# Value products of a last attention stage with the probabilities as the stationary side

## The diff under test

The sides of the value product are exchanged. The transposed probabilities of a head are the stationary side; 18 columns move: 8 text values, 8 image values, and the two masks of the segments, whose products are the two sums. The output then has tokens on the partitions, and 20 x 18 columns. ScalarE copies it to SBUF, VectorE inverts 40 columns, GpSimd multiplies and adds the two segments, TensorE transposes the 160 columns (128 and 32), ScalarE copies them, and the output product has two groups of rows (128 and 32). The last item is worked on in two parts: heads 0 to 15 as the other items, and heads 16 to 19, which VectorE multiplies and adds from PSUM. The spreading products, their 0/1 matrix and the summing blocks are gone.

```diff
+VW = 2 * D1 + 2
+FIRST_HEADS = P // D1
+OPARTS = [(b, 0, H1) for b in range(B - 1)] + [(B - 1, 0, FIRST_HEADS), (B - 1, FIRST_HEADS, H1)]
+LAST = len(OPARTS) - 1
...
 # TensorE, a window
                     for h in range(QH):
-                        z = (g * QH + h) * 32
-                        mm(o1[b % 2][32 * h:32 * h + 32, k * N:(k + 1) * N], vx[b % 2][:, z:z + 32],
-                           pT[:, w % 2, h * N:(h + 1) * N], g == 0, first == GROUP_W - 1)
-                    for h in range(QH):
-                        last = mm(sums1[b % 2][32 * h:32 * h + 32, :], sum_cols[:, g * 32:g * 32 + 32],
-                                  pT[:, w % 2, h * N:(h + 1) * N], False, g == Q1 - 1)
+                        last = mm(o_bank(b, g * QH)[:, g * QH + h, :], pT[:, w % 2, h * N:(h + 1) * N], vx[b % 2][:, g * QH + h, :],
+                                  True, True)
                     last.then_inc(av1_full, 1)
-                b, at = divmod(s - (Q1 - 1) - LAG1_V - 1, Q1)
-                if at == 0 and 0 <= b < B:
-                    pe.wait_ge(r1_done, b + 1)
...
-                    for k in range(OGROUPS):
...
-                            last = mm(r1[:, k * N:(k + 1) * N], spread[:, k, :], rden1, True, True)
...
                 b, at = divmod(s - (Q1 - 1) - LAG1_V - 3, Q1)
-                if at == 0 and 0 <= b < B:
...
-                        last = mm(y1, oT1[:, b % 2, k, :], wo3[:, k, :], k == 0, k == OGROUPS - 1)
-                    last.then_inc(y1_full, 1)
+                if at == 0 and 0 <= b < B - 1:
+                    turned(b)
+                b, at = divmod(s - (Q1 - 1) - LAG1_V - 4, Q1)
+                if at == 0 and 0 <= b < B - 1:
+                    y1_product(b)
+            for i in (LAST - 1, LAST):
+                turned(i)
+                y1_product(i)
...
+            def turned(i):
...
+                if h0 == 0:
+                    last = nc.tensor.transpose(oT_main, o_sum[:, 0:P], ident[:, :])
+                if h1 == H1:
+                    last = nc.tensor.transpose(oT_rest(b), o_sum[:, P:C], ident[:, :])
+                last.then_inc(oT1_full, 1)
+
+            def y1_product(i):
...
+                if h0 == 0:
+                    mm(y1, oT1[:, b % 2, 0, :], wo3[:, 0, :], True, False)
+                if h1 == H1:
+                    mm(y1, oT1[0:CR, b % 2, 1, :], wo3[0:CR, 1, :], False, True).then_inc(y1_full, 1)
...
 # GpSimd
-                        pool.memset(vz[:, :], 0.0).then_inc(vx_zero, 1)
...
+            def divided(i):
+
+                b, h0, h1 = OPARTS[i]
+                pool.wait_ge(r1_done, i + 1)
+                pool.tensor_tensor(o_scaled[:, h0:h1, :, :],
+                                   o_raw[:, h0:h1, 0:2 * D1].rearrange("p h (s d) -> p h s d", s=2),
+                                   rden1[:, h0:h1, :].unsqueeze(3).broadcast_to([P, h1 - h0, 2, D1]), ALU.mult).then_inc(o_mul, 1)
...
+                pool.tensor_tensor(o_sum[:, h0 * D1:h1 * D1].rearrange("p (h d) -> p h d", d=D1), o_scaled[:, h0:h1, 0, :],
+                                   o_scaled[:, h0:h1, 1, :], ALU.add).then_inc(o_added, 1)
...
 # ScalarE
+            def attended_copy(i):
...
+                nc.scalar.activation(o_raw[:, h0:h1, :], o_bank(b, h0)[:, h0:h1, :], ACT.Copy).then_inc(o_copied, 1)
...
 # VectorE
-                nc.vector.reciprocal(rden1, sums1[b % 2]).then_inc(r1_done, 1)
...
+                nc.vector.reciprocal(rden1[:, h0:h1, :], sums[:, h0:h1, 2 * D1:VW]).then_inc(r1_done, 1)
...
+            sums_inverted(LAST)
+            divided(LAST)
+            result(B - 1)
```

More of the change, by code:

```diff
@@ L47 @@
 SEGS = [(0, TEXT), (TEXT, N)]
-GROUP_W = 2
-OGROUPS = -(-Q1 // GROUP_W)
+VW = 2 * D1 + 2
+FIRST_HEADS = P // D1
+OPARTS = [(b, 0, H1) for b in range(B - 1)] + [(B - 1, 0, FIRST_HEADS), (B - 1, FIRST_HEADS, H1)]
+LAST = len(OPARTS) - 1
 LAG_T, LAG_O = 3, 4
@@ L138, in v_slot, with build @@
     return (a + c) % 2
-def build(nc, x_d, ctx_d, weights_d, rests_d, wo1, wo2, w2, b1_cols, rows, l1_kv, l1_wq, l1_wo, ident_d, mask_d, spread_d, out_d):
+def build(nc, x_d, ctx_d, weights_d, rests_d, wo1, wo2, w2, b1_cols, rows, l1_kv, l1_wq, l1_wo, ident_d, mask_d, out_d):
     es = ExitStack()
@@ L166, in build @@
         ident = sb("ident", [P, P])
-        mask = sb("mask", [P, QH + 2 + Q1 * 32])
-        spread = sb("spread", [P, OGROUPS, P])
+        mask = sb("mask", [P, QH + 2])
         minus_half, eps_t = sb("minus_half", [P, B]), sb("eps_t", [P, B])
@@ L171, in build @@
         zero = warm[:, 0:1]
-        head_mask, seg_mask, sum_cols = mask[:, 0:QH], mask[:, QH:QH + 2], mask[:, QH + 2:QH + 2 + Q1 * 32]
+        head_mask, seg_mask = mask[:, 0:QH], mask[:, QH:QH + 2]
         xc = sb("xc", [P, B, C])
@@ L220, in build @@
         wo3_at = 2 * KC * T + W1 * N
-        wo3 = staging[:, wo3_at:wo3_at + OGROUPS * C].rearrange("p (k n) -> p k n", n=C)
-        vx = [vz[:, i * H1 * 32:(i + 1) * H1 * 32] for i in range(2)]
+        wo3 = staging[:, wo3_at:wo3_at + 2 * C].rearrange("p (k n) -> p k n", n=C)
+        vx = [vz[:, i * H1 * VW:(i + 1) * H1 * VW].rearrange("p (h r) -> p h r", r=VW) for i in range(2)]
         kbd = [split[name][i][:, k * T:(k + 1) * T] for name in ("k1", "v1") for i in range(2) for k in range(2)]
@@ L229, in build @@
         xTr = staging[0:CR, T:2 * T]
-        oT1 = v_flat[:, 0:2 * OGROUPS * N].rearrange("p (b k n) -> p b k n", b=2, k=OGROUPS)
-        rden1 = v_flat[:, 2 * OGROUPS * N:2 * OGROUPS * N + N]
-        o_raw = v_flat[:, 2 * OGROUPS * N + N:2 * OGROUPS * N + N + OGROUPS * N]
+        oT1 = v_flat[:, 0:2 * 2 * N].rearrange("p (b k n) -> p b k n", b=2, k=2)
+        o_raw = v_flat[:, 4 * N:4 * N + H1 * VW].rearrange("p (h r) -> p h r", r=VW)
+        scaled_at = 4 * N + H1 * VW
+        o_scaled = v_flat[:, scaled_at:scaled_at + 2 * C].rearrange("p (h s d) -> p h s d", s=2, d=D1)
+        o_sum = v_flat[:, scaled_at + 2 * C:scaled_at + 3 * C]
+        rden1 = v_flat[:, scaled_at + 3 * C:scaled_at + 3 * C + 2 * H1].rearrange("p (h s) -> p h s", s=2)
         pA, pB, pS0, pS1, pT_, pO, pY0, pY1 = (es.enter_context(nc.psum_tensor(n, [P, 512], F32)) for n in
@@ L243, in build, with o_bank, oT_rest @@
         y1 = pA[:, 0:C]
[L245 to L248, removed]
+        o1 = [bank[:, 0:H1 * VW].rearrange("p (h r) -> p h r", r=VW) for bank in (pO, pY1)]
+        def o_bank(b, h0):
+            return o1[b % 2 if (b, h0) != (B - 1, FIRST_HEADS) else (b - 1) % 2]
+        oT_main = pA[:, 2 * P:2 * P + N]
+        def oT_rest(b):
+            return pA[0:CR, 2 * P + N:2 * P + 2 * N] if b < B - 1 else pB[0:CR, 0:N]
         def yout(b):
@@ L272, in build @@
             sem(n) for n in ("q_full", "qhi_done", "q_split", "qT_full", "qT1_done"))
-        s1_full, mx1_done, sub1_done, e1_done, t1_full, t1_done, av1_full, r1_done, r1_full, o_copied, o1_done, vx_zero = (
+        s1_full, mx1_done, sub1_done, e1_done, t1_full, t1_done, av1_full, r1_done, o_copied, o_mul, o_added = (
             sem(n) for n in ("s1_full", "mx1_done", "sub1_done", "e1_done", "t1_full", "t1_done", "av1_full", "r1_done",
-                             "r1_full", "o_copied", "o1_done", "vx_zero"))
+                             "o_copied", "o_mul", "o_added"))
+        oT1_full, oT1_done, vx_sums, last_mul, last_added = (
+            sem(n) for n in ("oT1_full", "oT1_done", "vx_sums", "last_mul", "last_added"))
         y1_full, x3_done, wo3_in = sem("y1_full"), sem("x3_done"), sem("wo3_in")
@@ L328, in _ @@
                     sp_eng.dma_start(mask[:, :], mask_d).then_inc(const_in, 16)
-                    sp_eng.dma_start(spread[:, :, :], spread_d).then_inc(const_in, 16)
                     sp_eng.dma_start(b1c[:, :], b1_cols).then_inc(const_in, 16)
@@ L338, in _ @@
                 sp_eng.wait_ge(lo_done[k], len(range(k, len(CHUNKS), SLOTS)))
-            sp_eng.dma_start(wo3, l1_wo.rearrange("k p n -> p k n")).then_inc(wo3_in, 16)
+            sp_eng.dma_start(wo3[:, 0, :], l1_wo[0:P]).then_inc(wo3_in, 16)
+            sp_eng.dma_start(wo3[0:CR, 1, :], l1_wo[P:C]).then_inc(wo3_in, 16)
             sp_eng.wait_ge(y_full, 2)
@@ L420, in _ @@
                         pool.wait_ge(cT_full, KC)
-                        pool.memset(vz[:, :], 0.0).then_inc(vx_zero, 1)
+                        pool.wait_ge(const_in, 16 * 2)
+                        for i in range(2):
+                            last = pool.tensor_tensor(vx[i][:, :, 2 * D1:VW], seg_mask.unsqueeze(1).broadcast_to([P, H1, 2]),
+                                                      zero.unsqueeze(2).broadcast_to([P, H1, 2]), ALU.add)
+                        last.then_inc(vx_sums, 1)
                 if a == 0:
@@ L441, in value_parts @@
             def value_parts(b):
-                pool.wait_ge(vx_zero, 1)
                 if b >= 2:
                     pool.wait_ge(av1_full, Q1 * (b - 1))
[L446 to L454, removed]
-                last.then_inc(v1_done, 1)
```

(163 more changed lines are left out.)

## The program it belongs to

```python
q = _split_heads(hidden_states @ Wq.T, H)            # 20 heads, D = 8
k, v = _split_heads(text @ Wk.T, H), _split_heads(text @ Wv.T, H)
out_text = _merge_heads(_attend(q, k, v, sm_scale))
k_ip, v_ip = _split_heads(ip @ Wk_ip.T, H), _split_heads(ip @ Wv_ip.T, H)
out_ip = _merge_heads(_attend(q, k_ip, v_ip, sm_scale))
out = (out_text + IP_SCALE * out_ip) @ Wo.T + bo     # IP_SCALE = 1.0
return out + residual
```

## Baseline

| | |
|---|---|
| median of 3 runs | 261.92 us (261.48 to 263.08) |
| the profiled execution's own time | 262.83 us |
| its span (slowest core, core 4) | 261.0 us |
| spans of all cores | 255.4 to 261.0 us |
| busy, whole span: PE, DVE, ACT, POOL | 240.0, 151.8, 143.0, 128.6 us |
| busy from 222.0 to 240.0 us: PE, DVE, ACT, POOL | 17.29, 15.76, 13.21, 11.21 us |
| busy from 240.0 to 254.4 us: PE, DVE, ACT, POOL | 14.37, 11.27, 10.37, 1.16 us |
| granted clock of TensorE in both stretches | 1.00 |

### One profiled run, no edit

The page is one execution under the profiler, slowest core; times in us unless marked ns, Lnnn a source line. Parts: engine busy times, 40 slices in busy tenths (PEclk is TensorE's granted clock), DMA queues, the critical chain, the costliest instruction groups (busy, mean ns, idle before and its releaser), DMA issues.

```text
span 261.0 us, 5557 instructions; the slowest of 8 cores (255.4 to 261.0 us)
## 1 busy us (share of the span) xinstructions
PE 240.0 (92%) x2006; PEld 195.3 (75%) x2006; DVE 151.8 (58%) x348; ACT 143.0 (55%) x488; POOL 128.6 (49%) x142
## 2 busy tenths in 40 slices
PE   5589978999999989988999999999979998899994
PEld 5357757778888868866788888877759886677773
DVE  0724676665555984725655555453294248799863
ACT  1555654655655653446856666354434537776760
POOL 0367828358783775404633663433452985773000
PEclk9956997999999999999999999999999999999999
DMA  7889898063330000300100000000000000000000
GB/s 69 208 184 247 185 288 267 8 182 89 89 90 2 3 0 0 116 0 1 39 3 3 0 3 0 4 0 0 3 16 1 3 0 0 3 3 15 3 16 25
DMA packets 11147, 14.11 MB, mean 54 GB/s; under 512 B 1008, under 2 KB 7920, under 8 KB 11120
## 3 DMA queue, kind: packets, MB, share of 16 engines
q1 hardware_dynamic: 10832, 13.53, 19.6%
q10 hardware_dynamic: 288, 0.23, 1.5%
HBM read 13.43 MB, written 0.33 MB: 53 GB/s over the span
## 4 chain that ended last, share of the span: by engine, by line
PE 69%; DVE 10%; DMA 8%; ACT 5%; POOL 4%; issue 2%; SPq 0%; DVEq 0%; POOLq 0%
PE pA L665 15%; PE pB L665 13%; PE pY L665 12%; PE pS L665 10%; PE pO L665 7%; PE pT_ L743 6%; DMA row<-in_rows 6%; ACT prob L527 3%; DMA xc<-in_x 3%; PE pY L971 2%; DVE nmx L1089 2%; PE pT_ L971 1%; DVE prob L1049 1%; DVE oT L1109 1%; POOL prob L388 1%
## 5 line engine op out<-in xcount | busy, mean ns | idle before, releaser
L527 ACT ACTIVATE prob<-pS,nmx 128x128 f32<-128x128 f32 x160 | 56.3, 379 | 27.6 <-DVE nmx L1089 27.6
L388 POOL TENSOR_TENSOR prob<-prob,rden 128x512 f32<-128x512 f32 x40 | 40.9, 1044 | 51.3 <-DVE rden L1098 51.1
L1089 DVE TENSOR_REDUCE nmx<-pS 128x4 f32<-128x512 f32 x40 | 25.7, 685 | 33.1 <-PE pS L665 33.1
L518 ACT ACTIVATE pT<-pT_ 128x512 f32<-128x512 f32 x29 | 17.6, 607 | 33.1 <-PE pT_ L743 33.0
L527 ACT ACTIVATION_READ_ACCUMULATOR prob<-pS,nmx 128x1 f32 x160 | 34.8, 217 | 0.0
L743 PE MATMUL pT_<-ident,prob 128*128 128x128 f32 x160 | 24.7, 277 | 3.6 <-POOL prob L388 2.2
L1083 DVE COPY kT<-pB 128x512 f32<-128x512 f32 x20 | 13.8, 690 | 21.9 <-PE pB L665 21.9
L665 PE MATMUL pS<-kT,qT 64*128 64x128 f32 x320 | 24.2, 292 | 1.6 <-ACT prob L527 1.3
L743 PEld LDWEIGHTS pT_<-ident,prob 128*128 128x128 f32 x160 | 19.1, 141 | 8.0 <-issue 3.3
L665 PEld LDWEIGHTS pS<-kT,qT 64*128 64x128 f32 x320 | 20.3, 194 | 6.2 <-issue 5.8
L665 PE MATMUL pO<-pT,V 128*64 128x128 f32 x320 | 21.9, 279 | 0.7 <-ACT pT L518 0.7
(11 more groups left out here) (243 smaller groups left out, 564.2 us busy)
## 6 DMA issues: line engine op xcount, KB each, us to landing
staging<-in_k SPq DMA_DIRECT2D x5, 320.0 KB, 10.2
staging<-in_v SPq DMA_DIRECT2D x4, 320.0 KB, 5.0
staging<-in_q SPq DMA_DIRECT2D x3, 320.0 KB, 3.0
strA<-in_wo SPq DMA_DIRECT2D x1, 800.0 KB, 11.7
strB<-in_wo SPq DMA_DIRECT2D x1, 800.0 KB, 10.5
staging<-in_q_rest SPq DMA_DIRECT2D x3, 240.0 KB, 4.6
row<-in_rows SPq DMA_DIRECT2D x1, 640.0 KB, 14.5
staging<-in_w SPq DMA_DIRECT2D x2, 320.0 KB, 3.1
```

The costliest lines, as they stand in the source:

```text
L388: pool.tensor_tensor(v, v, rden[:, u % 2, hh, :].unsqueeze(2).broadcast_to([P, B, N]), ALU.mult).then_inc(norm_done, 1)
L518: nc.scalar.activation(pT[:, hh, :], pT_[:, :], ACT.Copy).then_inc(t_done, 1)
L527: last = nc.scalar.activation(prob[:, u % 2, hh, b * N:(b + 1) * N], pS[hh][:, b * N:(b + 1) * N], ACT.Exp, bias=nmx[:, u % 2, hh, b:b + 1 ...
L1089: nc.vector.tensor_reduce(nmx[:, u % 2, hh, :], pS[hh][:, :].rearrange("p (b n) -> p b n", b=B), AX.X, ALU.max, negate=True).then_inc(m_do ...
```

## Forecast, written ahead of the run

TensorE was taken to bound the last stage, with VectorE only a little behind. Windows +5.6, batches -3.3 and end -0.5 gave +1.8 us, or +4.0 with dearer passes; likeliest +2.5, 264.4 us, range 258.5 to 268.5.

## Measured

Run time went up by 8.0%.

| | before | after |
|---|---|---|
| median time | 261.75 us (261.48 to 263.08, 4 runs) | 285.31 us (281.25 to 290.29, 4 runs) |
| ratio, 95% interval | | 1.0803 (1.0747 to 1.0858) |
| span of the profiled execution's slowest core | 261.0 us | 282.6 us (core 5) |
| granted clock over the span, by core | 0.974 to 1.000 | 0.887 to 0.924 |
| start of the first value product to start of the last addition (L1233, after L1296) | 35.9 us on each core | 55.3 to 55.7 us on seven cores, 64.8 us on core 5 |

The account below looks back on a forecast made before the run.

Parts of the forecast that it names:

- TensorE bounds the stage, and its losses count at once: Last stage from its second window on: TensorE runs almost without a gap, so its loss counts at once, its saving soon.
- A pass is paced by its 128-column load, estimated at 0.105 us, and eight take 0.85 us: Value products in the windows: 0.28 us more each, +5.6 us over 20 windows, or +7.8 if load and product don't fully overlap.
- The sum goes by durations at full clock: Whole kernel: terms priced from the earlier kernel's rows, 5.6 - 3.3 - 0.5 = +1.8 us, or +4.0 with the dearer pass.
- Spreading and a third of the output product are removed, -3.3 us: Three batches inside the loop: spreading 0.94 us and output product 1.10 to 0.73 us, against 0.22 us of new transposes.
- The division is hidden by two windows of slack: Three batches inside the loop: division moves to ScalarE and GpSimd and should be hidden; no time was charged for it.
- The end gains 0.5 us: After the last value product: reciprocal of 128 columns becomes one of 8; first 16 heads' chain, about 2.5 us, largely hidden.
- The other side: loads as cheap as the transposes': Value products: 140 ns loads, about 0.06 us a pass, 0.48 us a window, kernel 256.5 us; faster by over 1%: 0.20.

## Review

### Why the prediction was wrong

The main cause of the result is TensorE's clock. The exchanged value products took 0.80 us of a window's 1.57 us while streaming only 18 columns each behind 128-column loads, and the granted clock fell from 2.4 to 1.2 GHz on all eight cores. It then stayed down to the end of the stage; on the slowest core TensorE was busy for 48.00 of 48 us of this. A window took 2.98 us there. With 126 columns moved and nothing else changed in the stage, the clock stayed at 1.00 through the loop and the kernel took 266.1 us in place of 282.9: the clock cost about 17 us of the 21 that the change lost.

What set off the fall is known less well. In the changed kernel, in a version with 18 columns in the first ten windows and 126 in the others, and in one whose score product was given twice, the clock fell on all eight cores, and each of these 24 falls came in or within 3 us behind a wait of TensorE of 0.59 to 0.85 us. Core 4 of the changed kernel ran the same windows for 10 us without a gap at full clock, then waited 0.85 us, and its clock fell 2.7 us later. With 72 and 126 columns waits of up to 0.84 us left the clock up through the loop. So the narrow products were needed for the loss; whether they bring the clock down without a wait isn't shown.

Point by point:

- *TensorE bounds the stage, and its losses count at once.* Right. In the changed kernel nearly all of the chain in the loop is TensorE's.
- *A pass is paced by its 128-column load, estimated at 0.105 us, and eight take 0.85 us.* Borne out, though no run varied the load alone: 0.80 us at full clock, and 18, 72 and 126 moving columns gave the same 1.57 us a window. The comparison was too dear: the window grew by 0.13 us and not by 0.28, or 2.6 us for 20 windows in place of 5.6, since the neighbouring products changed their share too (scores 0.33 us in place of 0.43).
- *The sum goes by durations at full clock.* This is the step that failed. The rows of the kernel before all stood at clock 1.00, and the prediction carried that clock over to a stream of another kind. It saw that "only 18 columns move" and used it for the pace alone. Had the sum been taken at half clock, with 2.98 us a window, 20 windows would have shown some 31 us more, before the savings.
- *Spreading and a third of the output product are removed, -3.3 us.* Wrong in size and sign: it became some +2 us. Before, two value products with an item's spreading products between them start 2.11 us apart, and two with an output product between them 2.26 us, in windows of 1.44: 0.67 + 0.82 = 1.49 us an item. With 126 columns at full clock the same two gaps, with the two new transposes in place of the spreading products, are 2.41 and 2.85 us, in windows of 1.57: 0.84 + 1.28 = 2.12 us, 0.35 us of it a wait. The new output product's four passes, two of them with only 32 rows, took 1.00 us in the timeline beside 1.08 us for the old six, so the third of the passes that was dropped saved 0.08 us and not 0.37.

The kernel before, its chain, and the output product in its timeline:

```profile
240.99 0.57 PE pO L665 x16
...
243.10 0.57 PE pO L665 x16
...
244.54 0.57 PE pO L665 x16
...
246.80 0.57 PE pO L665 x16
```

```profile
245.04 1.08 PE L665 MATMUL pA<-staging,V 128*128 128x160 f32 x6
```

The changed kernel with 126 columns moved, TensorE's timeline:

```profile
246.15 1.05 PE L720 MATMUL pO<-vz,pT 128*128 128x126 f32 x8
247.56 0.33 PE L1016 MATMUL pA<-ident,V 128*128 128x128 f32 x1 [0.35 <-POOL V L482]
...
248.56 1.05 PE L720 MATMUL pO<-vz,pT 128*128 128x126 f32 x8
249.70 1.00 PE L720 MATMUL pA<-staging,V 128*128 128x160 f32 x4
...
251.41 1.05 PE L720 MATMUL pO<-vz,pT 128*128 128x126 f32 x8
```

- *The division is hidden by two windows of slack.* Wrong. The chain of copy, reciprocal, two GpSimd operations and transpose kept TensorE waiting for GpSimd 4 times, 2.2 us in all, in the kernel with 126 columns. It is a cost, and not the cause by itself: the clock held with these waits in place.
- *The end gains 0.5 us.* Small, as forecast, though the last windows' products are grouped differently. From the start of the last value products to the last addition's end it was 4.1 us with 126 columns (259.50 to 263.63 us), and before it was 4.6 us for the last two windows' products, given together, to the end (254.46 to 259.03 us).
- *The other side: loads as cheap as the transposes'.* Didn't occur; the loads took 192 ns, the transposes' 140. No way was named in which the time goes far above the range.

At full clock the stage from first value product to last addition is 40.7 us against 35.9 before: 2.6 us from the windows, some 2 from the dearer turning and output products with their waits (3 x 0.63, by item 1's), the rest not attributed. The kernel as a whole is then 1.1% slower (0.6 to 1.6%), 266.1 us, near the 264.4 us predicted. That nearness is partly luck: the windows grew by 3.0 us less than summed, and the turning and output products cost some 5 us more.

The Trainium skill, page "TensorE: Matmul & The Clock Gate", section "The HAM clock gate (the "warmup" mystery)", says that the array's clock is set by how busy TensorE has been recently, and that activity releases it. Here a TensorE that the profile calls busy for 48.00 of 48 us ran at half clock, so the profile's "busy" doesn't tell which clock is granted; the clock's own row does.

Left open: whether the changed kernel would keep its clock without the waits, as no version without them was run; and whether narrow products behind 32-column loads would also pull the clock down if they filled half of the time, since with the kernel before at 18 columns and its passes given three times they filled 38%, and the clock held.

### What to carry to other kernels

When a change exchanges the sides of a product so that the large operand is loaded and a small one moves, cost it at both clock levels: a window here was 1.57 us at one and 2.98 us at the other. Read the granted clock of the stretch before its busy time. If it falls while TensorE is busy, try moving more columns, even useless ones; up to 126 they cost nothing here. Look also at the waits just ahead of the fall. And price a product with fewer passes or rows by a measured row: here a third fewer passes saved 0.08 us of 1.08.

### What the runs showed of the hardware

- The clock stayed at 0.50 with TensorE busy 48.00 of 48 us, and came back on all eight cores when only the number of moving columns rose from 18 to 126. All 24 recorded falls in windows of 18 columns came in or within 3 us behind a wait of 0.59 to 0.85 us.
- Giving a 512-column product twice made the kernel 12.5 us faster or more (268.7 us in one run against 281.3 and 284.5).
- Narrow products in four column strips overlap closely: 16 passes of 18 columns took 0.25 us and 48 took 0.54 us, 0.016 and 0.011 us a pass, against 0.10 us for a pass behind a 128-column load.
- At half clock a 128-column load's pass went from 0.10 to 0.19 us (1.52 us for eight), and the load's record from 192 to 332 ns: the load slows with the clock.
